# Attention weights laid out by quad, experts taking their places one by one, and each group's sum spread over five block steps

## The chip, the cores and the metric

One core of one Trainium2 chip runs the whole kernel. The metric is device time of one execution in microseconds. Engines: TensorE (PE; PEld is its weight load), VectorE (DVE), ScalarE (ACT), GpSimd (POOL) and SyncE (SP), each with its own instruction stream. They wait for one another only through semaphores, and each goes through its stream strictly in order.

## The reference, cut to what matters

One decoder layer on x [32, 128, 256] with a context of the same shape, all in float32:

```python
x = _layernorm(x + _L0_attn_ref(x, wq, wkv, wo, bo))          # 16 heads of 64, softmax over a window
x = _layernorm(x + _L0_xattn_ref(x, ctx, ctx, ...))           # 4 heads, matrix-LSTM form with decays
x = _layernorm(x + _L0_ffn_ref(x, ...))                       # 8 experts, the best 2 of each token
# _L0_ffn_ref
scores = softmax(flat @ router_weight.T + router_bias)
topk_vals, topk_idx = top_k(scores, 2)
gu = einsum('th,ehf->tef', flat, gate_up_proj) + gate_up_bias
act = (clip(gu[..., I:], -7, 7) + 1.0) * gate * sigmoid(1.702 * gate)   # gate = min(gu[..., :I], 7)
out = sum over the two chosen experts of weight * (act @ down_proj + down_bias)
```

There are 4096 tokens. The last line needs each token's two expert rows added to its row after the second layer, and then a layer norm over 256 columns.

## The kernel before, in words

Every matrix that TensorE takes is split into a high and a low part of a float32r type, and a product is three matmuls: high by high, high by low, low by high.

**Groups and slots.** The tokens are 8 groups of 4 sequences. Attention goes through 128 slots, 16 to a group: a slot is one quad of 4 heads for one sequence (`q, s = divmod(n % 16, 4)`). The second layer and the router of a group run 20 slots behind its attention, as small pieces at slots that are written out by hand: `phase(n)` gives group and place k, and `a`, `b`, `c` (TensorE), `w0`, `w1` (ScalarE), `d0`, `d1`, `d2` (VectorE) and `slot` (POOL) say which piece belongs where. Slots 128 to 160 hold only such pieces, for the last two groups.

**Experts.** The router writes each token's two (token, weight) pairs into a table in HBM (`list_pairs`: four indirect DMAs twice per group). When groups 0 to 5 are done, `block_lists(0)` on VectorE counts blocks and names each block's expert, `load_lists(0)` on POOL reads the table back, and 55 blocks of 128 rows are known; groups 6 and 7 give 23 more (`block_lists(1)`, `load_lists(1)`). A block is one step on all engines: POOL `put(i-2)` and `fetch(i+5)` (scatter of a finished block, gather of a later one), TensorE `project_up(i)`, `transpose_rows(i+2)`, `project_down(i-2)`, `transpose_act(i-1)`, ScalarE and VectorE what stands between them. `steps_after(n)` says which steps follow slot n: from slot 131 on 8 steps to 5 slots, and all that are left after slot 160.

**Expert weights.** SP loads an expert raw into one of three buffers (`load_expert`), ScalarE writes its high part (`raise_expert`, two instructions), POOL its low part (`lower_expert`, L678 and L681). Experts 0 and 1 have places of their own in the tile `wx`; experts 2 to 7 go where attention's weights, xT and wo lie, so `raise_expert` waits for the end of all projections (2 to 5) or of attention (6, 7). `EXPERT_SLOTS` says in which slot each one is done on ScalarE and POOL.

**Sums.** A group's result is two expert rows and y2 added and normed: SP `load_sums(g)` loads three tiles into one of 2 buffers, VectorE `combine(g)` adds twice (L1407, L1409) and takes moments (L1412, L1418), POOL `output_scales` works out scale and shift, ScalarE `output_norm` applies them (L956), SP stores (L550). `combined_after(i)` puts VectorE's, POOL's and ScalarE's part of group g at the end of the same step: 57, 60, ... 72 for groups 0 to 5, and 79, the last, for 6 and 7.

## Time and profile before

| what | value |
|---|---|
| median of 3 runs | 1256.03 us (1255.74 to 1256.33) |
| the profiled execution | 1255.63 us, its span 1253.9 us |
| TensorE matmul busy | 1056.1 us, 84% of the span |
| VectorE | 841.9 us, 67% |
| ScalarE | 653.4 us, 52% |
| POOL | 476.8 us, 38% |
| mean granted TensorE clock | 0.931 |
| HBM | 50.23 MB read, 18.95 MB written |

All rows are of one profiled execution; the span is from its first instruction to its last, and about 1.7 us of the execution's time lie outside it. Times in rows are us from the start of the span. "out<-in" names the tiles that an instruction writes and reads; in brackets stands how long the engine was idle before it and what ended that. A busy TensorE isn't TensorE at its peak. Means over the whole span mix stages with different limits, so the stages are read one by one.

### The profile page before, as it was taken

The numbers are of one execution on the slowest core, as the hardware profiler recorded it, in microseconds if no ns is written. First come the engines' busy times: TensorE is split into PE (matmuls) and PEld (weight loads), VectorE is DVE, ScalarE is ACT, GpSimd is POOL, SyncE is SP. The second block draws the span as 40 slices with busy tenths as digits, with TensorE's granted clock in tenths as the row PEclk, the third lists the DMA queues.
The fourth block names the chain that finished last, engine by engine and source line by source line (L and its number), as shares of the span: only waits on it lengthen the run. The fifth ranks groups of instructions, "written<-read, shape, count | busy, mean of one in ns | idle before, by whom it ended". The sixth has DMA issues, their size and how long they took to land.

```text
span 1253.9 us, 24266 instructions
## 1 busy us (share of the span) xinstructions
PE 1056.1 (84%) x7480; PEld 849.9 (68%) x7480; DVE 841.9 (67%) x3296; ACT 653.4 (52%) x2251; POOL 476.8 (38%) x606
## 2 busy tenths in 40 slices
PE   5999999999999999999999998438888787855570
PEld 4788777778778778777777776335667675744460
DVE  6676567678678768767867868735667475545652
ACT  2666665666676665666675666414444333323331
POOL 6200003404503513521521532765468656534441
PEclk9999999999999999999999998759998898877885
DMA  5001000111110110120110011211122222264515
GB/s 184 12 18 35 20 18 18 35 60 18 36 34 8 32 58 19 31 64 18 19 51 2 18 52 52 95 46 60 55 56 59 73 68 45 78 208 137 161 47 159
DMA packets 69412, 70.75 MB, mean 56 GB/s; under 512 B 23132, under 2 KB 62081, under 8 KB 69290
## 3 DMA queue, kind: packets, MB, share of 16 engines
q1 hardware_dynamic: 59594, 48.60, 13.3%
q0 software_dynamic: 9696, 20.61, 5.7%
q8 instruction: 66, 1.08, 0.4%
q14 instruction: 56, 0.46, 0.1%
HBM read 50.23 MB, written 18.95 MB: 55 GB/s over the span
## 4 chain that ended last, share of the span: by engine, by line
PE 58%; DVE 12%; POOL 11%; ACT 8%; issue 6%; DMA 4%; SPq 0%; DVEq 0%; ACTq 0%; POOLq 0%
PE proj_bank L1566 13%; PE acc L1815 6%; PE proj_bank L1578 6%; PE acc L1618 5%; PE score_bank L1592 4%; PE prob_bank L1630 4%; PE prob_bank L1602 4%; PE log_bank L1668 2%; ACT big L792 2%; PE proj_bank L1840 2%; POOL pair_out L708 1%; POOL big L703 1%; PE prob_bank L1840 1%; PE acc L1811 1%; PE small_bank L1737 1%
## 5 line engine op out<-in xcount | busy, mean ns | idle before, releaser
L1566 PE MATMUL proj_bank<-wx 128*128 128x512 f32 x768 | 213.9, 414 | 12.9 <-ACT big L778 9.5
L792 ACT ACTIVATE big<-big,neg_max 128x128 f32<-128x128 f32 x512 | 198.3, 391 | 15.4 <-DVE neg_max L1056 15.2
L1566 PEld LDWEIGHTS proj_bank<-wx 128*128 128x128 f32 x768 | 135.8, 190 | 52.7 <-ACT big L778 12.5
L771 ACT ACTIVATE big<-proj_bank 128x512 f32<-128x512 f32 x128 | 76.4, 597 | 153.2 <-PE proj_bank L1566 153.2
L669 POOL DMA_INDIRECT pair_table<-pair,place_i x64 | 63.3, 990 | 218.9 <-DVE place_i L1297 202.1
L1076 DVE COPY big<-prob_bank 128x512 f32<-128x512 f32 x128 | 88.0, 687 | 76.2 <-PE prob_bank L1602 75.9
L708 POOL DMA_INDIRECT pair_out<-big,output_of x78 | 80.0, 1026 | 121.1 <-ACT big L939 114.0
L921 ACT ACTIVATE eT_hi<-score_bank 128x256 fp32r<-128x256 f32 x78 | 29.9, 383 | 174.6 <-PE score_bank L1804 173.2
L1052 DVE CUSTOM_DVE_ANT_0 big<-score_bank,mask 128x128 f32<-128x128 f32 x512 | 117.7, 284 | 3.2 <-issue 2.9
L1578 PE MATMUL proj_bank<-wx 128*128 128x256 f32 x726 | 114.0, 293 | 2.8 <-ACT big L771 2.8
L1578 PEld LDWEIGHTS proj_bank<-wx 128*128 128x128 f32 x726 | 94.7, 191 | 10.5 <-ACT big L771 3.6
L792 ACT ACTIVATION_READ_ACCUMULATOR big<-big,neg_max 128x1 f32 x512 | 97.0, 189 | 0.0
L1069 DVE TENSOR_TENSOR big<-big,inv_denom 128x512 f32<-128x512 f32 x128 | 94.0, 734 | 4.4
L1815 PE MATMUL acc<-wx,eT_hi 128*128 x312 | 95.8, 434 | 0.0
L1592 PE MATMUL score_bank<-big 64*128 64x128 f32 x1024 | 92.1, 299 | 1.2 <-DVE row_max L1052 1.2
L1618 PE MATMUL acc<-wx,oT_hi 128*128 128x256 f32 x512 | 92.7, 303 | 0.0
L1804 PE MATMUL score_bank<-ident,big 128*128 128x128 f32 x156 | 33.9, 303 | 67.9 <-DVE eT_lo L1370 45.5
L1602 PE MATMUL prob_bank<-ident,big 128*128 128x128 f32 x512 | 79.1, 277 | 12.9 <-DVE oT_lo L1012 12.0
L1630 PE MATMUL prob_bank<-big 128*64 128x128 f32 x1024 | 84.8, 287 | 5.0 <-DVE big L1076 4.2
L703 POOL DMA_INDIRECT big<-y_rows,token_of x78 | 77.2, 989 | 27.2 <-issue 17.9
L1375 DVE TENSOR_SCALAR big<-acc 128x256 f32<-128x256 f32 x78 | 32.6, 418 | 76.5 <-PE acc L1815 76.3
L1592 PEld LDWEIGHTS score_bank<-big 64*128 64x128 f32 x1024 | 67.5, 187 | 23.5 <-issue 22.1
(287 smaller groups left out, 2434.7 us busy)
## 6 DMA issues: line engine op xcount, KB each, us to landing
early<-pair_out SPq DMA_DIRECT2D x16, 512.0 KB, 5.7
big<-in_x_dram SPq DMA_DIRECT2D x8, 512.0 KB, 3.9
x_res<-in_x_dram SPq DMA_DIRECT2D x8, 512.0 KB, 4.0
x_res<-in_ctx_dram SPq DMA_DIRECT2D x8, 512.0 KB, 6.5
early<-in_ctx_dram SPq DMA_DIRECT2D x32, 128.0 KB, 2.9
y_rows<-early SPq DMA_DIRECT2D x8, 512.0 KB, 3.1
early<-y_rows SPq DMA_DIRECT2D x8, 512.0 KB, 8.1
out_dram<-early SPq DMA_DIRECT2D x8, 512.0 KB, 3.0
```

What stands on the lines that cost most here:

```text
L703: pool.indirect_dma_start(x_buf(i), None, y2_rows[part_of_block(i)], bass.IndirectOffsetOnAxis(ap=token_of[:, i:i + 1], axis=0)).then_inc( ...
L708: pool.indirect_dma_start(pair_out, bass.IndirectOffsetOnAxis(ap=output_of[:, i:i + 1], axis=0), scaled_of(i), None).then_inc(out_stored[i ...
L792: act.activation(probs[:, k, h, :], probs[:, k, h, :], ACT.Exp, bias=neg_max[:, k, h:h + 1], scale=ATT_SCALE, accum_out=row_sum[:, k, h:h ...
L1052: dve.tensor_tensor_reduce(probs[:, k, h, :], score_bank[h % 2][:, (h // 2) * P:(h // 2 + 1) * P], mask[:], 1.0, MASKED, ALU.add, ALU.max, ...
L1069: dve.tensor_tensor(probs[:, k], probs[:, k], inv_denom[:].unsqueeze(2).to_broadcast([P, QH, P]), ALU.mult).then_inc(S["weights_ready"], 1)
L1566: last = pe.matmul(proj_bank[:], w[:, c, col:col + P], xT_[:, c, :], start=(k == 0), stop=(k == 3 * KC - 1))
L1578: last = pe.matmul(to[:, 0:QF], xT_[:, c, s * P:(s + 1) * P], w[:, c, col:col + QF], start=(k == 0), stop=(k == 3 * KC - 1))
L1592: last = pe.matmul(score_bank[h % 2][:, (h // 2) * P:(h // 2 + 1) * P], qkT[rows, q % 2, h // 2, toks], qkT[rows, q % 2, OC + h // 2, toks ...
L1602: last = pe.transpose(prob_bank[:, h * P:(h + 1) * P], probs[:, n % 2, h, :], ident[:])
L1618: last = pe.matmul(out_, oT[:, c, :], w[:, OC * q + c, :], start=(q == 0 and s % 2 == 0 and k == 0), stop=(q == QUADS - 1 and k == 3 * OC ...
L1630: last = pe.matmul(oT_bank[DH * (h % 2):DH * (h % 2 + 1), (h // 2) * P:(h // 2 + 1) * P], values[:, q % 2, s, h * DH:(h + 1) * DH], probsT ...
L1815: last = pe.matmul(up_bank[i % 2][:], xT(x_, i)[:, c * P:(c + 1) * P], wx[:, bass.ds(at_ + lo + c * 2 * FI, 2 * FI)], start=False, stop=(x ...
```

## The change

- **Layout.** `w_hi`, `w_lo`, `wo_hi` and `wo_lo` become lists, one part for each quad: quad q's query, key and value columns, high and low, fill exactly the place of expert 2 + q; xT and wo together those of experts 6 and 7. Wo is split in four pieces on VectorE and POOL, not in one.
- **Places taken one by one.** Expert 2 + q waits only for its quad's projections of the last group, expert 6 for all projections and quad 0's output, expert 7 for attention's end. Slots change from 124, 125, 127, 128, 129, 130 to 113, 117, 120, 124, 126, 129. Two raw buffers are left, and the second serves expert 6 alone. SP issues the loads of experts 3 and 4 inside its loop over groups.
- **Lists.** The second set of pair stores of a group moves one slot ahead (k = 11, not 12), `block_lists(0)` from slot 128 to 126. Steps begin after slot 130, not 131, at 7 to 5 slots, not 8 to 5. The second list is transposed and taken after step 49, not 51.
- **Sums.** `combine` is cut in three: `add_second`, `add_y2` and `sum_stats`, at the ends of three steps; `output_scales` comes one step later and `output_norm` one more. A group begins at steps 60, 63, ... 75 (groups 0 to 5), 80 and 83. Steps 80 to 87 hold nothing else. The first tile of a sum, which holds the result too, has 3 buffers; the other two have 2. y2 is loaded ahead of the pairs, and SP stores a group two places later in its queue.

The core of the diff (the other lines that index `w_hi`, `w_lo`, `wo_hi`, `wo_lo`, `listing` and `sums` change in the same way):

```diff
-EXPERT_SLOTS = ((0, 66), (1, 82), (2, 124), (3, 125), (4, 127), (5, 128), (6, 129), (7, 130))
-FIRST_STEP_SLOT = 131
+EXPERT_SLOTS = ((0, 66), (1, 82), (2, 113), (3, 117), (4, 120), (5, 124), (6, 126), (7, 129))
+FIRST_STEP_SLOT = 130
+NAME_SLOTS = ((0, SLOTS - 2), (1, ALL_SLOTS - 1))
 LIST_SLOTS = ((0, SLOTS), (1, ALL_SLOTS - 1))
-LIST_STEP = 51
+LIST_STEP = 49
+FIRST_SUM = FIRST_BLOCK[1] + 5
+SUM_STEPS = [FIRST_SUM + 3 * g for g in range(PARTS[0][1])]
+SUM_STEPS += [NB + 2 + 3 * k for k in range(GROUPS - PARTS[0][1])]
+ALL_STEPS = SUM_STEPS[-1] + 5
...
-    first = (n - FIRST_STEP_SLOT) * 8 // 5
-    return range(first, NB + 2 if n == ALL_SLOTS - 1 else (n + 1 - FIRST_STEP_SLOT) * 8 // 5)
-
-
-def combined_after(i):
-
-    first = FIRST_BLOCK[1] + 2
-    if i == NB + 1:
-        return range(PARTS[1][0], GROUPS)
-    g, r = divmod(i - first, 3)
-    return range(g, g + 1) if r == 0 and 0 <= g < PARTS[0][1] else range(0)
+    first = (n - FIRST_STEP_SLOT) * 7 // 5
+    return range(first, ALL_STEPS if n == ALL_SLOTS - 1 else (n + 1 - FIRST_STEP_SLOT) * 7 // 5)
+
+
+def sums_at(i, piece):
+
+    return [g for g in range(GROUPS) if SUM_STEPS[g] + piece == i]
...
-        w_hi = grid(wx, at, KC, 3 * INNER)
-        w_lo = grid(wx, at + KC * 3 * INNER, KC, 3 * INNER)
+        w_hi = [grid(wx, at + (2 * q) * KC * 3 * QF, KC, 3 * QF) for q in range(QUADS)]
+        w_lo = [grid(wx, at + (2 * q + 1) * KC * 3 * QF, KC, 3 * QF) for q in range(QUADS)]
         at += 2 * KC * 3 * INNER
         xT_hi = grid(wx, at, KC, GT)
         xT_lo = grid(wx, at + KC * GT, KC, GT)
         at += 2 * KC * GT
-        wo_hi = grid(wx, at, INNER // P, DM)
-        wo_lo = grid(wx, at + INNER * DM // P, INNER // P, DM)
+        wo_hi = [grid(wx, at + (2 * q) * OC * DM, OC, DM) for q in range(QUADS)]
+        wo_lo = [grid(wx, at + (2 * q + 1) * OC * DM, OC, DM) for q in range(QUADS)]
...
-        raws = [raw0, big[:, 0:WX], big[:, 5632:5632 + WX]]
-        RAW_OF = (0, 0, 0, 1, 0, 1, 0, 2)
+        raws = [raw0, big[:, 512:512 + WX]]
+        RAW_OF = (0, 0, 0, 0, 0, 0, 1, 0)
...
+        def listing(p):
+
+            at_ = (4096, 7168)[p]
+            return big[:, at_:at_ + 2 * P].rearrange("p (r k) -> p r k", k=2)
...
-        sums = [[grid(early, (3 * k + c) * GS * DM, GS, DM) for c in range(3)] for k in range(2)]
-        NR = len(sums)
+        NR = 2
+        NY = 3
+        first_sums = [grid(early, k * GS * DM, GS, DM) for k in range(NY)]
+        other_sums = [[grid(early, (NY + 2 * k + c) * GS * DM, GS, DM) for c in range(2)] for k in range(NR)]
+
+        def sums(g):
+            return first_sums[g % NY], *other_sums[g % NR]
...
-                if RAW_OF[e] == 2:
-                    sp.wait_ge(S["oT_done"], SLOTS)
...
                     load_context_rows(g - 1)
+                    if g == GROUPS - 1:
+                        load_expert(3)
                     load_context(g - 1)
                     sp.wait_ge(S["yc_done"], GS * g)
                     sp.dma_start(x_res[:], rows_of(x, g)).then_inc(S["xres_loaded"], 16)
                 if g == 1:
                     load_biases()
+                if g == GROUPS - 1:
+                    load_expert(4)
                 if g >= 2:
                     store_y2(g - 2)
                 if g == 2:
...
                     load_expert(1)
                 if g == 5:
                     load_expert(2)
-            load_expert(3)
-            load_expert(4)
             load_expert(5)
-            load_context_rows(GROUPS - 1)
             load_expert(6)
             load_expert(7)
+            load_context_rows(GROUPS - 1)
             load_context(GROUPS - 1)
             store_y2(GROUPS - 2)
             store_y2(GROUPS - 1)
 
-            def load_sums(g):
-                part = part_of_group(g)
+            def load_y2(g):
                 if g >= NR:
-                    sp.wait_ge(y_stored[g % NR], 16 * (g // NR))
+                    sp.wait_ge(S["sum_step"], 2 * (g - NR + 1))
                 elif g == 0:
                     sp.wait_ge(S["place_i_ready"], GROUPS)
+                    sp.wait_ge(S["blocks_named"], 4)
                     sp.wait_ge(S["y2_stored"], 16 * GROUPS)
+                sp.dma_start(sums(g)[2], y2_view(g)).then_inc(r_loaded[g % NR], 16)
+
+            def load_pairs(g):
+                part = part_of_group(g)
+                if g >= NY:
+                    sp.wait_ge(y_stored[g % NY], 16 * (g // NY))
                 if g == PARTS[part][0]:
                     for k in range(NV):
                         sp.wait_ge(out_stored[k], out_stores(k, FIRST_BLOCK[part] + PBLOCKS[part]))
                 for c in range(2):
-                    sp.dma_start(sums[g % NR][c], pair_out[c * TOKENS + g * GT:c * TOKENS + (g + 1) * GT, :]
+                    sp.dma_start(sums(g)[c], pair_out[c * TOKENS + g * GT:c * TOKENS + (g + 1) * GT, :]
                                  .rearrange("(s p) d -> p s d", p=P)).then_inc(r_loaded[g % NR], 16)
-                sp.dma_start(sums[g % NR][2], y2_view(g))\
-                    .then_inc(r_loaded[g % NR], 16)
-
-            for g in range(NR):
-                load_sums(g)
+
+            def store(g):
+                sp.wait_ge(S["y_done"], GS * (g + 1))
+                sp.dma_start(rows_of(out, g), sums(g)[0]).then_inc(y_stored[g % NY], 16)
+
             for g in range(GROUPS):
-                sp.wait_ge(S["y_done"], GS * (g + 1))
-                sp.dma_start(rows_of(out, g), sums[g % NR][0]).then_inc(y_stored[g % NR], 16)
-                if g + NR < GROUPS:
-                    load_sums(g + NR)
-            for k in range(NR):
-                sp.wait_ge(y_stored[k], 16 * len(range(k, GROUPS, NR)))
-
+                load_y2(g)
+                if g < PARTS[1][0]:
+                    load_pairs(g)
+                if g >= NR:
+                    store(g - NR)
+            for g in range(PARTS[1][0], GROUPS):
+                load_pairs(g)
+            for g in range(GROUPS - NR, GROUPS):
+                store(g)
+            for k in range(NY):
+                sp.wait_ge(y_stored[k], 16 * len(range(k, GROUPS, NY)))
...
+            for q in range(QUADS):
+                pool.wait_ge(S["wo_hi_ready"], q + 1)
+                pool.tensor_tensor(wo_lo[q], wo_raw[:, OC * q:OC * (q + 1), :], wo_hi[q].bitcast(F32), ALU.subtract)\
+                    .then_inc(S["wo_ready"], 1)
...
+                if p == 0:
+                    pool.wait_ge(S["oT_done"], SLOTS - GS)
...
+                if k in (10, 11) and is_group(j - 1):
+                    list_pairs(j - 1, k - 10)
...
-                if k in (10, 12) and is_group(j - 1):
-                    list_pairs(j - 1, (k - 10) // 2)
...
-                    for g in combined_after(i):
+                    for g in sums_at(i, 3):
                         output_scales(g)
...
-                    act.wait_ge(S["block_done"], SLOTS)
-                    act.wait_ge(S["v_done"], SLOTS)
-                if 6 <= e:
+                    last = SLOTS - UNITS + GS * min(e - 1, QUADS)
+                    act.wait_ge(S["block_done"], last)
+                    act.wait_ge(S["v_done"], last)
+                if e == 6:
+                    act.wait_ge(S["wo_done"], SLOTS - UNITS + GS)
+                if e == 7:
                     act.wait_ge(S["wo_done"], SLOTS)
                 act.activation(hi[:, 0:split], raw[:, 0:split], ACT.Copy).then_inc(S["ew_hi_ready"], 1)
...
-                    for c in combined_after(i):
+                    for c in sums_at(i, 4):
                         output_norm(c)
...
-            def combine(g):
-                r = sums[g % NR]
+            def add_second(g):
+                r = sums(g)
                 dve.wait_ge(r_loaded[g % NR], 48 * (g // NR + 1))
                 dve.tensor_tensor(r[0], r[0], r[1], ALU.add).then_inc(S["sum_step"], 1)
-                dve.wait_ge(S["sum_step"], 6 * g + 1)
+
+            def add_y2(g):
+                r = sums(g)
+                dve.wait_ge(S["sum_step"], 2 * g + 1)
                 dve.tensor_tensor(r[0], r[0], r[2], ALU.add).then_inc(S["sum_step"], 1)
-                dve.wait_ge(S["sum_step"], 6 * g + 2)
+
+            def sum_stats(g):
+                r = sums(g)
+                dve.wait_ge(S["sum_step"], 2 * g + 2)
                 for s in range(GS):
-                    dve.bn_stats(e_stats[:, s, :], r[0][:, s, :]).then_inc(S["sum_step"], 1)
-                dve.wait_ge(S["sum_step"], 6 * (g + 1))
+                    dve.bn_stats(e_stats[:, s, :], r[0][:, s, :]).then_inc(S["e_stats_ready"], 1)
+                dve.wait_ge(S["e_stats_ready"], GS * (g + 1))
                 stand_apart(dve, S["dve_passed"])
...
-            dve.tensor_copy(wo_hi, wo_raw).then_inc(S["wo_hi_ready"], 1)
+            for q in range(QUADS):
+                dve.tensor_copy(wo_hi[q], wo_raw[:, OC * q:OC * (q + 1), :]).then_inc(S["wo_hi_ready"], 1)
...
-                for p, m in LIST_SLOTS:
+                for p, m in NAME_SLOTS:
...
-                    for c in combined_after(i):
-                        combine(c)
+                    for c in sums_at(i, 0):
+                        add_second(c)
+                    for c in sums_at(i, 1):
+                        add_y2(c)
+                    for c in sums_at(i, 2):
+                        sum_stats(c)
```

## Rows read from the trace of the kernel before

**Rows 1.** Stages by windows: length, then each engine's busy us, clock, DMA share, GB/s.
```profile
800.00:835.00 35.00, 6.15 (x27) 4.56 (x27) 15.89 (x43) 6.88 (x15) 28.07 (x31) 0.51 0.22 73
835.00:1043.50 208.50, 174.87 (x988) 142.76 (x989) 130.31 (x415) 82.37 (x227) 121.46 (x136) 0.92 0.21 63
1043.50:1101.90 58.40, 45.79 (x240) 38.56 (x238) 31.99 (x97) 18.16 (x50) 33.90 (x35) 0.85 0.26 66
1101.90:1215.30 113.40, 67.00 (x324) 55.42 (x322) 65.43 (x170) 38.26 (x97) 44.95 (x58) 0.77 0.47 147
1215.30:1253.90 38.60, 5.35 (x35) 4.40 (x33) 12.01 (x29) 7.31 (x17) 7.32 (x12) 0.61 0.43 136
```

**Rows 2.** Timeline of TensorE: start, us, line, then idle before and releaser.
```profile
1093.17 0.48 PE L1811 MATMUL acc<-bias_rows,bias_sel 128*128 128x512 f32 x1
...
1096.06 0.48 PE L1811 MATMUL acc<-bias_rows,bias_sel 128*128 128x512 f32 x1
...
1117.45 0.66 PE L1804 MATMUL score_bank<-ident,big 128*128 128x128 f32 x2 [13.74 <-DVE eT_lo L1370]
...
1136.32 0.66 PE L1804 MATMUL score_bank<-ident,big 128*128 128x128 f32 x2 [5.96 <-DVE eT_lo L1370]
```

**Rows 3.** Timeline of VectorE: a step, and a sum within one.
```profile
1095.06 0.42 DVE L1375 TENSOR_SCALAR big<-acc 128x256 f32<-128x256 f32 x1 [0.62 <-PE acc L1815]
...
1126.79 1.22 DVE L1407 TENSOR_TENSOR early<-early 128x1024 f32<-128x1024 f32 x1
...
1131.14 0.39 DVE L1375 TENSOR_SCALAR big<-acc 128x256 f32<-128x256 f32 x1
```

**Rows 4.** Waits from 1102 to 1216 us: total us, times, longest.
```profile
ACT early L956 <- POOL e_shift L128: 49.6, 6, 14.7
...
PE score_bank L1804 <- DVE eT_lo L1370: 43.0, 6, 13.7
```

**Rows 5.** Chain of waits, once in each group of attention: start, us.
```profile
440.06 3.53 PE log_bank L1668 x8
...
540.13 3.53 PE log_bank L1668 x8
...
638.97 3.53 PE log_bank L1668 x8
```

**Rows 6.** Timeline of VectorE: the same line in the first and second list.
```profile
803.32 4.08 DVE L1343 TENSOR_SCALAR expert_of<-expert_of 128x55 f32<-128x55 f32 x1
...
1047.92 0.18 DVE L1343 TENSOR_SCALAR expert_of<-expert_of 128x23 f32<-128x23 f32 x1
```

**Rows 7.** Timeline of POOL ahead of step 0.
```profile
802.80 0.96 POOL L669 DMA_INDIRECT pair_table<-pair,place_i  x1 [0.30 <-issue]
...
810.96 0.98 POOL L689 DMA_INDIRECT big<-pair_table,source_i  x1 [3.62 <-DMA pair_table<-pair,place_i]
...
818.13 2.34 POOL L678 TENSOR_TENSOR wx<-raw,wx 128x1024 fp32r<-128x1024 f32 x1
...
821.65 2.35 POOL L678 TENSOR_TENSOR wx<-big,wx 128x1024 fp32r<-128x1024 f32 x1
...
829.50 1.09 POOL L703 DMA_INDIRECT big<-y_rows,token_of  x1 [0.17 <-issue]
```

**Rows 8.** Waits from 1043 to 1102 us.
```profile
PE score_bank L1804 <- DMA big<-y_rows,token_of: 10.7, 2, 5.8
...
POOL big L689 <- issue: 6.2, 1, 6.2
POOL big L703 <- DVE token_of L1365: 3.9, 1, 3.9
```

**Rows 9.** Chain of waits at the end: start, us.
```profile
1223.68 2.39 DMA pair_out<-big,output_of
...
1227.69 6.83 DMA out_dram<-early
...
1241.80 1.24 DVE early L1407
```

54 lines of the change are left out of this document (26 added, 28 removed).

## The prediction, made before the changed kernel was run

> **What bounds the kernel now.** I read the stages first, then the waits of the late stages, then each engine's timeline around the longest waits, and the chain last. Up to 800 us, in attention, TensorE is busy for 737 of 765 us and is the bound; what can be won there is little. Behind it lie 78 steps of the experts' blocks, and I cut that part where TensorE begins a step (its first matmul there is L1811). [rows 1] has five stages: the gap between attention and step 0, steps 0 to 46 among the last slots, 46 to 59, 59 to 77 with the sums of the first six groups, and the end. TensorE is busy in them for 6.2 of 35.0 us, 174.9 of 208.5, 45.8 of 58.4, 67.0 of 113.4 and 5.4 of 38.6. An undisturbed step takes 2.89 us from one L1811 to the next [rows 2], and there TensorE is the bound: VectorE waits 0.62 us in it and so works 2.27 [rows 3]. Eighteen such steps would be 52 us; those from 59 to 77 take 113.4. In them TensorE waits 43.0 us for VectorE's L1370, and ScalarE 49.6 us for POOL's shift [rows 4]: a sum goes from VectorE to POOL to ScalarE inside one step, ScalarE's next copy (L921, for L1370) stands behind its L956, and the loop stands still, 13.74 us the first time, with the loads, and about 6 each later time [rows 2]. A group thus takes some 17.7 us (L1811 of step 60 starts at 1120.8, that of step 75 at 1209.3, five groups).
>
> **Part 1: experts one by one.** Attention's quads free their places as the last group passes them, so experts 2, 3 and 4 are split in slots 113 to 120, no longer in 124 to 127; expert 5 comes at 124, 6 at 126, 7 at 129. What one costs among attention slots is shown by experts 0 and 1: the group with an expert took 100.07 us from one L1668 to the next, the one without 98.84 [rows 5]. So 1.2 each, 3.6 for the three that move to where TensorE is full; the other end is the blocked time below.
>
> Here VectorE stands still while POOL lowers: L1343 took 4.08 us at 803.3, and ended with POOL's L681, where the same line took 0.18 us later [rows 6]. The Trainium skill ("SBUF — State Buffer", Who interferes with whom) says that VectorE and GpSimd share a port pair that one of them holds for the whole instruction while the other blocks fully. By that rule six experts could take six whole lowerings from VectorE, 6 × 3.5 = 21 us; by [rows 5] they take 6 × 1.2 = 7, since TensorE had other work in the meantime.
>
> The gap before step 0 is a chain on POOL, which works 28.1 of its 35.0 us [rows 1]: the last store into pair_table is issued at 802.80, behind two lowered experts; the list load waits 3.62 us for it at 810.96; scales, heads and experts 6 and 7 follow; the first fetch goes out at 829.50 [rows 7]. After the change: place numbers about 1.8 us later (3.6 for the three experts, less half of what experts 2 and 3 took there from VectorE, some 3.6); four pair stores (1.27 each), expert 6 (3.5, one L678 to the next), four more, so the last at about 800. It lands 7.2 us later as now, the list load goes out at 808. From there now 18.5 us to the fetch; after it, without expert 6 (3.5) and one heads (4.2), and with VectorE's list still to take behind those heads, some 12.5 (the difference is 10.8; I add 1.7 for the take). Fetch at 820.5 for 829.5, step 0 at 826: **9 won** (bounds 0, if VectorE's list naming of 8 us, moved to slot 126, delays the last two attention slots by as much; 25, if only 10 of the 35 us stay). The naming costs about 4 us in slot 126 without POOL's lock, and is no longer in TensorE's way at 808; I set one against the other.
>
> **Part 2: 7 steps to 5 slots for 8 to 5.** By slot 160 42 steps are done, not 46. Four steps fewer take 4 × 2.89 = 11.6 off 208.4, but the chains of the slots lose cover (TensorE idles 33.6 us there [rows 1]): I add 4, and 3 for the heads of slot 131, now behind step 0 and its fetches. From step 0 to 42: **203.8** (bounds 197 and 211).
>
> **Part 3: the second list.** From 46 to 59 now 58.4, 20.7 above 13 × 2.89. POOL's list load waits 6.2 us for the pair stores, its fetch waits 3.9 for the lists, and TensorE waits 10.7 for rows [rows 8]. Afterwards the two sets of four pair stores stand in slots 158 and 159, ahead of the steps of 159, whose two puts and fetches (5 us of POOL) cover most of the landing, and lists are taken at step 49, before POOL's fetch of block 55 needs them. POOL is still 10 us behind by the two sets. I take half: 10 above 17 × 2.89 = **59.1** from 42 to 59 (bounds 49 and 70).
>
> **Part 4: the sums.** Same instructions, in five steps: VectorE L1407, L1409, L1412 with L1418 at the ends of three steps, POOL one later, ScalarE one later still; each asks for what was due a step before. A sum takes 4.35 us of VectorE, 1126.79 to 1131.14 [rows 3]. Three steps and a sum are 3 × 2.27 + 4.35 = 11.2 on VectorE, over the 8.7 of TensorE: VectorE becomes the bound at 3.72 a step. I add 0.2, as L956's 2.07 us stand ahead of a copy that L1370 needs. Steps 59 to 77: two at 2.89, sixteen at 3.9, **68.2** for 113.4. Below lies VectorE's own work, 65.4 in this stage [rows 1], above the old 113.4 if each hand-over still stops the loop. Transfers: the stage moved 147 GB/s at a share of 0.47 [rows 1]; the same bytes in 68 us are 245 GB/s at 0.78. A load is asked for when the store three groups back has landed, and is used about four steps (16 us) later; at the end of the kernel three loads beside a store took 7 us, from 1226.19 to the add at 1233.17. Behind the waiting VectorE instruction stands the whole step, so this cover counts.
>
> **Part 5: the end.** The last put goes out at 1223.68 and lands in 2.39. Group 7's loads now wait for the store of group 5, queued behind group 6's loads and itself 6.83 us long, and its first add starts at 1241.80, 12.1 before the end [rows 9]. With three buffers and y2 loaded early, both pairs of loads go out together: first add 7 us after the landing, as now, the second 4.4 later on VectorE: 11.5 + 12.1 = 23.6 after the landing, for 27.8 now. The last put comes some 10 us after step 77's start, 8.4 now, VectorE being behind: **36.0** for 38.6 (bounds 33 and 41).
>
> **At nothing.** The quads' layout keeps every matmul's shape. Wo in four pieces adds three small instructions on VectorE and POOL, 0.2 each by L1343's short run, at most 0.6 ahead of the first slot. SP's loads of experts 3 and 4 now stand ahead of the context and the y2 store; they wait for POOL at slots 113 and 117, while those need slots 116 and 119 anyway and are used from slot 126; were POOL four slots late, that cover would be gone and slot 126 would wait as long. SP's first y2 load waits for the naming of part 2, some 20 steps before its use.
>
> **The sum.** 826.1 + 203.8 + 59.1 + 68.2 + 36.0 = 1193.2 of span, against 1253.9. The profiled execution took 1255.63, 1.7 more than its span, and the median of the runs is 1256.03: **1195**, 61 less. A difference under 0.2% (2.5 us) couldn't be told from none.
>
> **The rivals.**
> - *Loads late.* SP's one queue holds a group's loads behind a store that waits for ScalarE. For it: stores have taken up to 6.83 us under load. Against it: three buffers. Were each group to wait 3 us, 18 more: 1213. Chance 0.15.
> - *The lock counts in full.* Six experts, each holding VectorE for 3.9 us (4.08 less 0.18) with nothing to cover it: 23 us for 3.6, 1214. For it: from slot 124 on TensorE has no projections left. Against it: [rows 5]. Chance 0.10. This is the case that the page named above would make if no work covered the lock.
> - *The gap closes.* The start wins 25, not 9: 1179. Against it, POOL's list chain. Chance 0.08.
> - *No change:* sums cost what they did and the start gives nothing; 0.02.
> - *Slower.* The pieces each stop the loop as one sum does now: a hand-over inside a step cost 17.7 − 8.7 = 9.0 us for a group; at five places of 3.5 each a group costs 8.7 + 17.5 = 26.2, 51 us more than now in six groups, less 15 won elsewhere: 1292. It decides from 20 us a group. Against it: each piece's input is a step old. Chance 0.04.
>
> My forecast has 0.61; its own range is 1180 to 1210. The range for all is 1171 to 1221, which takes in the late loads, the lock and the closed gap. Faster 0.94 (0.61 + 0.15 + 0.10 + 0.08), same 0.02, slower 0.04.
>
> **What would show it.** Step 0 near 826; gaps of 6 us before L1804 gone from steps 60 to 77 and VectorE without idle time there, starts 3.9 apart; no wait of L1407 for its loads but in the last two groups; L956 not waiting; L1407 of group 7 right behind group 6's moments. It is wrong if TensorE still stops at each sum, if attention's last group grows by over 10 us, or if L1407 waits for transfers.

## The result, and the profile after

The changed kernel took 1225.63 us (median of four runs, 1220.9 to 1229.38), the kernel before beside it 1256.18: a ratio of 0.9743, 95% interval 0.9697 to 0.9789. So it is 31 us faster (27 to 38), and 61 were forecast; the time lies 4.6 us above the range. The profiled execution took 1225.14 us, its span is 1223.2.

First the stages, by windows of the changed kernel with the cuts at the same places as in [rows 1]: up to step 0, steps 0 to 42 (the slots end there now), 42 to 59, 59 to 77, and the end. After the length come busy time and count of TensorE, its weight loads, VectorE, ScalarE and POOL, the granted clock, the DMA share and GB/s.

```profile
800.00:833.10 33.10, 12.29 (x72) 9.63 (x73) 17.57 (x66) 3.94 (x11) 22.86 (x29) 0.61 0.11 31
833.10:1044.40 211.30, 165.67 (x919) 135.06 (x924) 124.03 (x393) 79.34 (x219) 117.48 (x134) 0.88 0.19 57
1044.40:1110.70 66.30, 55.21 (x310) 47.08 (x309) 41.62 (x124) 24.61 (x68) 41.43 (x43) 0.90 0.36 83
1110.70:1183.80 73.10, 62.01 (x326) 50.16 (x324) 59.58 (x159) 33.09 (x87) 48.08 (x52) 0.93 0.71 220
1183.80:1223.20 39.40, 6.36 (x35) 5.13 (x32) 14.64 (x38) 11.31 (x25) 12.80 (x19) 0.57 0.42 133
```

The fourth row is the gain: 73.1 us for 113.4, at 220 GB/s for 147. Ahead of it nothing was won: step 59 begins at 1110.7, for 1101.9 in the kernel before [rows 1] and 1089.0 in the forecast. One execution of each doesn't size that loss, since three kernels of the experiments whose engines do the same as before up to there (sums_only, sums_scales, narrow_y2) begin step 59 at 1109.9 to 1111.6.

Step 0 begins at 833.1, 2 us earlier than before; the forecast was 826.1. But this execution was 5.6 us behind already at slot 112, ahead of the first slot whose work the change moves. These are the transposes of that slot's probabilities, before and after:

```profile
701.05 0.60 PE L1602 MATMUL prob_bank<-ident,big 128*128 128x128 f32 x4
```

```profile
706.61 0.60 PE L1641 MATMUL prob_bank<-ident,big 128*128 128x128 f32 x4
```

From there to step 0 it took 126.5 us for 134.0. That stretch took 126.5 to 129.1 in the four kernels with the start of the change (the changed one, no_sums, scales_first, rate_8) and 133.5 to 135.7 in the seven with the start of before, so the start by itself won some 6 us. From step 0 to 59 it took 277.7 us for 266.8: 277.7 to 280.8 in five kernels with these steps (the changed one, no_sums, scales_first, name_128, six_128), 266.8 to 272.6 in the four with the steps of before. There the loss is.

Next the timeline of all engines between attention and step 0, which answers to [rows 6, 7]: the naming of the lists (L1334 is its first instruction) beside the lowering of expert 6 (L701, L704), TensorE's last probabilities (L1641), the last pair store (L692), the list load (L714), the scales of attention's residual (L118), expert 7 and the first fetch (L728).

```profile
796.70 2.36 POOL L701 TENSOR_TENSOR wx<-big,wx 128x1024 fp32r<-128x1024 f32 x1
797.34 2.95 DVE L1334 TENSOR_TENSOR counts<-carry,start 128x8 f32<-128x8 f32 x1
798.99 1.27 POOL L704 TENSOR_TENSOR wx<-big,wx 128x512 fp32r<-128x512 f32 x1
804.24 0.96 POOL L692 DMA_INDIRECT pair_table<-pair,place_i  x1 [0.31 <-issue]
806.23 1.09 PE L1641 MATMUL prob_bank<-ident,big 128*128 128x128 f32 x4 [9.69 <-DVE oT_lo L1040]
810.01 1.06 POOL L714 DMA_INDIRECT big<-pair_table,source_i  x1 [0.21 <-issue]
816.30 0.20 POOL L118 TENSOR_TENSOR a_rstd<-a_mv,eps_all 128x4 f32<-128x4 f32 x1 [5.23 <-DVE a_mv L1070]
822.44 2.34 POOL L701 TENSOR_TENSOR wx<-raw,wx 128x1024 fp32r<-128x1024 f32 x1
827.48 1.09 POOL L728 DMA_INDIRECT big<-y_rows,token_of  x1 [1.48 <-DVE token_of L1390]
```

VectorE's subtraction of eight columns takes 2.95 us and ends with POOL's L704; TensorE waits 9.69 us ahead of attention's last slot, whose probabilities go out at 806.2 (at 792.2 before; from slot 112 on that is 99.6 us for 91.2). The list load no longer waits for its pair stores (0.21 for the 3.62 of [rows 7]), but POOL then waits 5.23 for moments that come out of the late last slot. What POOL saved, it waits for again.

The sums, which answer to [rows 2 to 4]: from the timeline one hand-over between steps 68 and 70, and then two rows of the waits from 1110.7 to 1183.8.

```profile
1146.03 1.22 DVE L1440 TENSOR_TENSOR early<-early 128x1024 f32<-128x1024 f32 x1
1146.32 0.98 POOL L126 TENSOR_TENSOR e_shift<-e_mv,e_rstd 128x4 f32<-128x4 f32 x1
...
1147.77 2.08 ACT L984 ACTIVATE early<-early,e_shift,e_rstd 128x256 f32<-128x256 f32 x4 [2.39 <-POOL e_shift L129]
...
1149.75 0.36 ACT L949 ACTIVATE eT_hi<-score_bank 128x256 fp32r<-128x256 f32 x1
...
1150.14 0.42 DVE L1398 TENSOR_TENSOR eT_lo<-score_bank,eT_hi 128x256 fp32r<-128x256 f32 x1 [2.23 <-ACT eT_hi L949]
...
1150.71 0.41 PE L1843 MATMUL score_bank<-ident,big 128*128 128x128 f32 x2 [1.32 <-DVE eT_lo L1398]
```

```profile
ACT early L984 <- POOL e_shift L129: 8.6, 4, 2.4
...
PE score_bank L1843 <- DVE eT_lo L1398: 3.5, 3, 1.3
```

The loop no longer stands still for a sum: TensorE's 43.0 us of waiting at that place are 3.5, ScalarE's 49.6 are 8.6. But one hand-over inside a step is left, POOL's shift to ScalarE's norm, and behind the norm the copy, VectorE and TensorE as before, smaller.

The second list, answering to [rows 8], by the waits from 1044.4 to 1110.7:

```profile
PE score_bank L1843 <- DMA big<-y_rows,token_of: 9.4, 2, 5.9
POOL big L714 <- DMA pair_table<-pair,place_i: 5.3, 1, 5.3
```

And the end, answering to [rows 9], by the timeline:

```profile
1194.02 1.06 POOL L733 DMA_INDIRECT pair_out<-big,output_of  x1 [0.42 <-issue]
...
1203.78 1.23 DVE L1435 TENSOR_TENSOR early<-early 128x1024 f32<-128x1024 f32 x1 [12.68 <-DMA early<-pair_out]
...
1208.15 1.19 DVE L1435 TENSOR_TENSOR early<-early 128x1024 f32<-128x1024 f32 x1
...
1212.24 2.07 ACT L984 ACTIVATE early<-early,e_shift,e_rstd 128x256 f32<-128x256 f32 x4 [16.53 <-POOL e_shift L129]
1214.34 0.38 DVE L1452 BATCH_NORM_AGGREGATE e_mv<-e_stats 128x2 f32<-128x6 f32 x4 [2.30 <-ACT early L984]
```

Both last groups are added back to back, as forecast, and then the moments of the second (L1452) wait 2.30 us until the norm of the first is done. VectorE's stream has this wait written in it, so that POOL's next scale and shift don't fall on those that the norm still reads.

### The profile page after: what moved, and what is told of

It is laid out like the page before. It is cut to its first block, busy times and chain, and to the rows that moved or that the text cites. A ratio compares the mean times of both kernels' runs of the same rounds, so it can differ in the third digit from the quotient of the medians.

```text
span 1223.2 us, 24246 instructions
## 1 busy us (share of the span) xinstructions
PE 1049.4 (86%) x7449; PEld 846.5 (69%) x7480; DVE 840.0 (69%) x3299; ACT 652.2 (53%) x2251; POOL 484.3 (40%) x609
## 4 chain that ended last, share of the span: by engine, by line
PE 57%; DVE 15%; ACT 10%; POOL 9%; issue 6%; DMA 3%; another core or an unknown queue 0%; DVEq 0%; ACTq 0%; POOLq 0%; SPq 0%
PE proj_bank L1605 13%; PE proj_bank L1617 6%; PE acc L1854 6%; PE acc L1657 5%; PE prob_bank L1669 4%; PE score_bank L1631 4%; PE prob_bank L1641 4%; PE log_bank L1707 2%; ACT big L817 2%; DMA big<-y_rows,token_of 1%; PE log_bank L1765 1%; PE prob_bank L1879 1%; PE acc L1850 1%; POOL pair_out L733 1%; PE small_bank L1776 1%
## 5 line engine op out<-in xcount | busy, mean ns | idle before, releaser
L692 POOL DMA_INDIRECT pair_table<-pair,place_i x64 | 62.8, 982 | 224.9 <-DVE place_i L1325 207.4
L733 POOL DMA_INDIRECT pair_out<-big,output_of x78 | 83.0, 1064 | 110.0 <-ACT big L967 103.8
L1641 PE MATMUL prob_bank<-ident,big 128*128 128x128 f32 x512 | 79.6, 279 | 23.5 <-DVE oT_lo L1040 22.5
L1641 PEld LDWEIGHTS prob_bank<-ident,big 128*128 128x128 f32 x512 | 59.7, 144 | 41.5 <-DVE big L1097 27.1
L728 POOL DMA_INDIRECT big<-y_rows,token_of x78 | 77.3, 991 | 24.8 <-issue 16.6
```

The source lines that it names most:

```text
L733: pool.indirect_dma_start(pair_out, bass.IndirectOffsetOnAxis(ap=output_of[:, i:i + 1], axis=0), scaled_of(i), None).then_inc(out_stored[i ...
L1641: last = pe.transpose(prob_bank[:, h * P:(h + 1) * P], probs[:, n % 2, h, :], ident[:])
```

## The experiments

Eighteen kernels in three questions: which part of the change won and lost, what sets the sums, and what the parts ahead of the sums do. The chips differ (the kernel before took 1256 us beside the changed one, 1258 to 1262 beside the others), so kernels are compared by their ratio to it. Stage times are of one profiled execution each. Executions of one kernel differ by up to 14 us, the longest at the lowest mean granted clock: the six of sums_scales took from 1205.6 us (0.945) to 1219.5 (0.934), and that last one is its profiled one. So a difference of a few us between two stages counts only where a row of its own, or several kernels, show it.

```
kernel          median    ratio, 95% interval         step 0   step 59   59-77   end
before          1256.2    1                            835.1    1101.9   113.5   38.5
changed         1225.6    0.9743  0.9697-0.9789        833.1    1110.7    73.0   39.4
no_sums         1265.6    1.0054  1.0035-1.0073        829.8    1110.6   112.2   39.5
sums_only       1215.2    0.9658  0.9623-0.9692        838.5    1111.1    72.0   39.4
scales_first    1223.5    0.9698  0.9659-0.9738        832.7    1113.5    70.0   38.2
sums_scales     1210.4    0.9603  0.9575-0.9632        839.7    1111.6    68.6   37.5
narrow_y2       1209.5    0.9592  0.9556-0.9627        837.6    1109.9    67.3   35.1
name_128        1225.6    0.9724  0.9694-0.9755        831.9    1112.3    74.0   39.1
six_128         1226.8    0.9742  0.9711-0.9772        830.8    1109.8    74.1   39.7
rate_8          1219.8    0.9691  0.9666-0.9716        829.5    1102.5    71.9   38.8
sums_53         1217.7    0.9674  0.9640-0.9709        836.8    1111.0    72.8   38.9
sums_75         1219.5    0.9692  0.9664-0.9721        839.2    1107.2    71.9   38.8
pairs_11        1216.9    0.9663  0.9640-0.9685        837.7    1108.5    69.0   38.1
slots_alone     1219.5    (one execution)              928.9    1112.3    67.0   38.4
alone_46        1212.9    0.9632  0.9594-0.9671        924.2    1102.9    68.1   38.0
rate_1          1225.4    0.9712  0.9680-0.9744        838.3    1116.7    67.1   41.3
experts_early   1209.9    0.9602  0.9572-0.9632        834.0    1102.2    66.2   38.5
early_75        1213.4    0.9620  0.9587-0.9652        836.5    1104.0    66.9   39.0
early_pairs     1218.5    0.9672  0.9640-0.9704        838.3    1110.2    67.9   37.6
early_130       1223.4    0.9703  0.9671-0.9735        830.0    1112.3    68.3   37.5
```

### Which part won

**sums_only** is the kernel before with the sums of the change; **no_sums** is the change with the sums of before.

> The kernel before with the spread sums and three result buffers alone: experts, weight layout, pair stores, naming and the 8-to-5 rate stay as before. Theory: the whole gain is in the sums (steps 59 to 77 went from 113.4 to 73.1 us in the changed kernel's trace), and the rest loses, since step 59 began 8.9 us later than before. Then this kernel beats the changed one: step 59 near 1102, steps 59 to 77 in 73, the end in 39, about 1216. Rival: the sums need the rest of the change (steps fed later, lists earlier); then 59 to 77 takes longer here and the time is 1226 or more.

> The changed kernel with the sums as before (one step, two buffers): experts one by one, layout, pair stores, naming and the 7-to-5 rate alone. Theory that the rest loses: step 59 near 1111 as in the changed kernel, steps 59 to 77 in 113 as before, about 1264 against 1256. Rival, the working of the prediction (parts 1 to 3 win 13): 1243.

Both went with the theory that all of the gain is the sums and the rest loses. The sums alone win 3.42%, 43 us (39 to 48); the rest alone costs 0.54%, 6.8 us (4.4 to 9.2). The difference, 36, lies in the interval of what the whole change gave (27 to 38). Beside the spread sums the rest costs more: the changed kernel lies 0.85 points above sums_only, 11 us. The spreading, the third buffer and y2's earlier load are one edit here and weren't run apart.

### What sets the sums

**scales_first**, on the changed kernel:

```
-                    step(i)
                     for g in sums_at(i, 3):
                         output_scales(g)
+                    step(i)
```

> The changed kernel with POOL's root and shift of a sum ahead of the put and the fetch of their step, not behind them. Theory: the sums still have a hand-over inside a step, ScalarE waits 2.4 us a group for POOL's shift and VectorE then waits for ScalarE's copy; with the shift earlier steps 59 to 77 take 67 to 69 for 73.1, the time is about 1221. Rival: POOL's small instructions are as late anyway, since they are slowed beside VectorE's adds (0.80 us for 0.19), and the put is late instead: 73 or more, 1226 or more.

Steps 59 to 77 took 70.0 for 73.1, between the theory and its rival, and the ratio fell by 0.45 points, inside the intervals. **sums_scales**, the same edit on sums_only, shows it again:

> The spread sums alone on the kernel before, and POOL's root and shift ahead of its put and fetch. Theory: both gains add, 1215.2 less some 3: 1212. Rival: no more than the spread sums alone, 1215.

1210.4, 0.55 points below sums_only, 68.6 for 72.0. Each pair of intervals overlaps; that both bases moved alike speaks for some 5 us, but doesn't show it. ScalarE's wait for POOL's shift is no longer among the waits of either. **narrow_y2** takes work from VectorE (on sums_scales) by leaving out all but 8 of 256 columns of y2:

```
-                dve.tensor_tensor(r[0], r[0], r[2], ALU.add).then_inc(S["sum_step"], 1)
+                dve.tensor_tensor(r[0][:, :, 0:8], r[0][:, :, 0:8], r[2][:, :, 0:8], ALU.add).then_inc(S["sum_step"], 1)
```

> The spread sums with POOL's scales first, where the second addition of a sum (y2) covers 8 of 256 columns only, so that most of y2 is left out of the output and VectorE has some 1.1 us less for each group. Theory that VectorE is the bound of steps 59 to 77: six groups less 1.1 each, 62 for 68.6 us there. Rival: hand-overs or loads set that stage: 67 to 69.

The stage took 67.3, not 62. Its windows, sums_scales first and narrow_y2 below:

```profile
1111.60:1180.20 68.60, 60.12 (x325) 48.38 (x324) 58.94 (x159) 32.63 (x86) 46.76 (x54) 0.95 0.74 232
```

```profile
1109.90:1177.20 67.30, 59.78 (x325) 47.74 (x323) 54.65 (x159) 32.88 (x87) 46.22 (x54) 0.97 0.74 236
```

VectorE has 4.3 us less to do and the stage is 1.3 shorter, at a clock of 0.97 for 0.95. VectorE is not the bound. TensorE's matmuls cover 60 of 68 us there, and its waits for rows are 5.1 and 3.8 us; what makes 18 steps take 68 us that take 52 undisturbed stays open.

### The start

**name_128** moves the first naming from slot 126 back to 128 (`NAME_SLOTS = ((0, SLOTS), ...)`), **six_128** also splits expert 6 in 128.

> The changed kernel with the first naming of the lists moved back from slot 126 to slot 128. Theory: VectorE's naming beside the lowering of expert 6 holds up the last transposes of attention (TensorE waited 9.7 us there) and through them the residual's moments for which POOL waits 5.2; without it step 0 begins at 825 to 828 for 833.1, and the time is 1218 to 1221. Rival: the list load only waits for the naming instead; step 0 at 833 or later, 1226.

> The changed kernel with expert 6 split in slot 128 instead of 126 and the naming in 128 too. Theory: POOL's lowering of expert 6 holds VectorE before attention's last slot (TensorE's gap before that slot was 9.7 us in the changed kernel and 6.4 with the naming alone moved); then the last slot's transposes come at 794 to 797 for 806.2, but the step stage ends where it did, since its slots set it: step 42 still near 1044 to 1048, the time 1222 to 1228. Rival: the start is worth its time: step 0 and step 42 come 5 or more earlier, 1220 or less.

Attention's last probabilities came 98.5 and 94.0 us after slot 112's, for 99.6 to 102.2 in the kernels with both in slot 126. So the naming delays them by 1 to 4 us and expert 6 by 4.5. The time didn't follow: 0.9724 and 0.9742 for 0.9743. In name_128 the list load waits 6.39 us for the naming instead, as its rival had it, though step 0 came at 831.9; for six_128 the theory held. **experts_early** is sums_scales with the early experts, the layout and the early naming, all else as before:

> The spread sums with POOL's scales first and of the rest of the change only the experts one by one, the layout by quad and the early naming; pair stores, 8 to 5 and the first step in slot 131 as before. Theory: splitting experts earlier is worth little, because attention's last slot is late by some 9 us beside expert 6 and what POOL saves there it waits for again; step 0 begins 1 to 4 us earlier, 1207 to 1211 for 1210.4. Rival, the prediction's part 1: step 0 begins 9 earlier and the time falls by as much, 1202. Third: the last slot's delay counts in full and it is slower than 1214.

1209.9, 0.9602 for 0.9603: the early experts give and cost nothing that the intervals (0.3 points to each side) would show. From slot 112 on, its last probabilities take 102.2 us (91.1 in sums_scales), its step 0 132.5 (135.5): 3 us won, as the theory had it. **early_130** adds only the first step in slot 130:

```
-FIRST_STEP_SLOT = 131
+FIRST_STEP_SLOT = 130
```

> The same kernel with the first step in slot 130 for 131 (8 to 5 as before, so one or two steps more by the last slot), and nothing else. Theory: step 0 begins 2 to 3 us earlier, the head's work of slot 131 goes behind its fetches and comes 6 to 10 later, and the time is the same or longer: 1209 to 1214. Rival, the prediction's part 1: every microsecond by which step 0 is earlier counts: 1205 to 1208.

Step 0 begins 4 us earlier, and the kernel is slower by 1.0 point, 13 us, more than the theory had. POOL's timeline shows what was bought with what: L668 begins the head's work of slot 131, L728 is the first fetch, L714 the second list's load. First experts_early, then early_130.

```profile
824.10 0.62 POOL L668 TENSOR_TENSOR early<-early,h_mv 128x256 f32<-128x256 f32 x1 [0.71 <-DVE h_mv L1223]
828.44 1.09 POOL L728 DMA_INDIRECT big<-y_rows,token_of  x1 [0.17 <-issue]
...
1055.02 0.96 POOL L692 DMA_INDIRECT pair_table<-pair,place_i  x1 [0.30 <-issue]
1062.24 1.21 POOL L714 DMA_INDIRECT big<-pair_table,source_i  x1 [6.25 <-issue]
```

```profile
824.38 1.08 POOL L728 DMA_INDIRECT big<-y_rows,token_of  x1 [1.48 <-DVE token_of L1390]
...
831.76 0.62 POOL L668 TENSOR_TENSOR early<-early,h_mv 128x256 f32<-128x256 f32 x1
...
1070.88 0.96 POOL L692 DMA_INDIRECT pair_table<-pair,place_i  x1 [0.30 <-issue]
1079.63 1.20 POOL L714 DMA_INDIRECT big<-pair_table,source_i  x1 [7.79 <-DMA pair_table<-pair,place_i]
```

The first fetch is 4.1 us earlier and the head's work, now behind six fetches, 7.7 later: step 0 didn't come earlier by less waiting, it overtook a slot's work. The slots stay behind by as much, as TensorE's gate products of the next group show (experts_early, then early_130):

```profile
853.10 3.60 PE L1707 MATMUL log_bank<-early,gate_w 128*8 128x512 f32 x8 [1.11 <-ACT early L830]
```

```profile
860.78 3.60 PE L1707 MATMUL log_bank<-early,gate_w 128*8 128x512 f32 x8 [1.11 <-ACT early L830]
```

At the other end two more steps stand ahead of slot 160 (48 for 46), its pair stores go out 16 us later, the list 17, and step 52 begins 15.3 us after step 51 (5.1 in experts_early). The edit moves both ends at once, and how the 13 us are shared between them isn't shown. Two more steps ahead of slot 160 cost nothing clear of noise where the start was left alone (sums_53, below).

### Rate and second list

**rate_8** is the changed kernel at 8 steps to 5 slots, the list taken after step 51; **sums_53** and **sums_75** are sums_only at 5 to 3 and at 7 to 5, **early_75** is experts_early at 7 to 5.

> The changed kernel with 8 steps to 5 slots from slot 130 instead of 7, so that 46 steps and not 42 are done by the last slot (second list taken after step 51). Theory: the chains of the slots themselves fill the interleaved stage and steps hide in it (in the four kernels with 7 to 5 step 42 began at 1044 to 1048 whether step 0 began at 829.8 or 833.1). Then step 46 begins at 1044 to 1048 here, four steps of 2.89 less follow, and the time is 1212 to 1216 for the changed kernel's 1225.6. Rival, the prediction's working: TensorE's steps set that stage, step 46 begins some 11 us later, and nothing is won: 1224 or more.

> The spread sums alone on the kernel before, with 5 steps to 3 slots from slot 131 for 8 to 5: 46 steps ahead of the last slot's for 44. Theory that steps hide in the slots: the end of the interleaved stage stays within 2 us, two steps fewer follow, 1209 to 1211. Rival: POOL's and TensorE's queues are full at 8 to 5, the slots grow by as much: 1215.

> The spread sums alone on the kernel before, with 7 steps to 5 slots from slot 131 for 8 to 5, and nothing of the experts, naming or pair stores. Theory: the slower rate is what costs; a slot waits for POOL, which is behind by the steps' puts and fetches whatever the rate, and five steps fewer as cover win it nothing, so the slots end within some 4 us of where they did and those steps come behind: 1222 to 1228 for 1215. Rival, that TensorE's steps set the stage: 1213 to 1216.

> The kernel with spread sums, scales first and early experts (1209.9, ratio 0.9602), with 7 steps to 5 slots for 8 to 5 from slot 131 and nothing else of the rest. Theory that the rate costs: a step among the slots costs less there than behind them (the gaps of the slots are filled), so five steps moved behind bring 4 to 7 more: 1214 to 1217, 0.964 to 0.966. Rival, the prediction's view that the steps cost their 2.89 wherever they stand: 1209 to 1211.

These expectations count steps ahead of slot 159 (but for the 42 of the first); ahead of the last slot, 160, it is 48 for 42 in rate_8, 48 for 46 in sums_53 and 40 for 46 in sums_75 and early_75. 8 to 5 wins 0.5 points in the changed kernel (6 us, half of what the theory had, and the intervals just overlap; step 46 came at 1051.7, between the two forecasts), and 7 to 5 costs 0.34 and 0.18 on the others, 5 to 3 costs 0.16, all inside the intervals. The theories of sums_53 (1209 to 1211) and sums_75 (1222 to 1228) both missed, and early_75 lies between its theory and its rival. The rate is worth little by itself.

**slots_alone** puts the first step into slot 159 (sums_scales), **alone_46** takes the second list there after step 46, **rate_1** is sums_scales with one step to a slot and the list after step 46.

> All 78 steps behind the last slot (first step slot 159 for 131), so that slots 131 to 158 run with no steps among them. Theory: these slots are a chain of waits of their own, of 100 us or more with TensorE mostly idle, of which the steps fill the gaps; 44 steps of 2.89 (127) and the chain together would be 230 or more where 203 to 208 were measured. Rival: the chain is short, 60 us or less, and the stage is TensorE's and POOL's work with little hidden.

> As the kernel with all steps behind the slots (1219.5 in one execution), the second list taken after step 46 for 51, so that it lies well ahead of its use. Theory: the 3.8 us of stall left at steps 52 to 54 go: 1214 to 1216. Rival: 1219.

> The spread sums with POOL's scales first on the kernel before (1210.4), but one step to a slot for 8 to 5, so that 28 steps and not 44 are done by the last slot; second list taken after step 46. Theory: slots and steps add up (with no step among the slots step 59 began at 1112.3, with 44 at 1111.6), and the one thing that the rate changes is how many steps are left to cover the second list; with 31 of them its stall goes from 21 us to 5 or so, less what little overlap is lost: 1198 to 1203. Rival: fewer steps among the slots lose as much cover as the stall gives: 1208 to 1213.

The chain theory of slots_alone nearly met its first half (the slots by themselves take some 94 us, TensorE busy for 40). But a kernel that hides no step at all, alone_46, takes 1212.9 (its theory had 1214 to 1216), 0.3 points more than sums_scales and inside the intervals. Here are its windows, the slots and steps 0 to 59, and then those of experts_early, steps 0 to 46 among slots and 46 to 59:

```profile
830.00:924.20 94.20, 40.25 (x168) 24.94 (x170) 29.57 (x145) 19.12 (x47) 42.10 (x58) 0.55 0.11 21
924.20:1102.90 178.70, 174.01 (x1049) 151.26 (x1049) 133.94 (x373) 83.45 (x232) 113.42 (x117) 0.98 0.28 87
```

```profile
834.00:1043.90 209.90, 176.74 (x985) 144.22 (x989) 131.13 (x416) 82.33 (x227) 121.72 (x136) 0.91 0.21 62
1043.90:1102.20 58.30, 45.73 (x239) 38.47 (x237) 32.95 (x100) 18.84 (x52) 33.85 (x35) 0.85 0.28 76
```

46 steps at 2.89 and 94 us of slots are 227. The 94 us begin where POOL is done with slot 131; in experts_early that is at its first fetch, 828.4, which is 5.6 ahead of step 0, so 215.4 us stand against the 227: the interleaving hides some 12 us of 133. The second list then costs 58.3 − 13 × 2.89 = 20.7 over plain steps, where alone_46 has 178.7 − 59 × 2.89 = 8.2 over all 59. So what the interleaving wins is about what its second list loses: from that point to step 59 it is 272.9 us in alone_46 and 273.8 in experts_early. rate_1 has the worst of both and refutes its theory: it is slower by 1.1 points, hides 3 (29 × 2.89 + 94, less the 174.9 us from its first fetch to step 29), and its list still stalls for 21 us (steps of 10.7, 4.6, 9.1 and 4.6 from 30 to 34, of 5.1 and 4.4 to 48). The stall doesn't depend on how many steps are left; it is POOL, which waits at the list load (6.1 us in rate_1) with the puts and fetches behind it. In alone_46 nearly all of these come after it. The Trainium skill ("Perfetto Trace Analysis", Optimization Strategy) says that interleaving stretches bound by different engines may help; here it gave 0.3%, inside the intervals.

**pairs_11** (on sums_scales) and **early_pairs** (on experts_early) move the pair stores alone (the lines taken out stood below the head's work, behind `layer_scales`):

```
+                if k in (10, 11) and is_group(j - 1):
+                    list_pairs(j - 1, k - 10)
                 if k in (11, 13, 15) and is_group(j):
                     heads(j, (k - 11) // 2)
...
-                if k in (10, 12) and is_group(j - 1):
-                    list_pairs(j - 1, (k - 10) // 2)
```

> The spread sums and POOL's scales ahead of its put, on the kernel before, with both sets of pair stores moved ahead as in the changed kernel (positions 10 and 11 of a group, ahead of the head's work). Theory: the second list's stall was 17 us over 2.89 a step in the changed kernel and 21 before, so this part of the change is good by itself: 1206 for 1210.4. Rival: the stores move ahead of the head's work that attention waits for, and give it back: 1210 or more.

> The same kernel with both sets of pair stores moved to positions 10 and 11 of a group, ahead of the head's work, and nothing else. Theory: the second list's stall shrinks by 3 to 4 us, and the head's work of slots 127, 143 behind four more stores gives it back with more: 1212 to 1217. Rival, the prediction's part 3: 1202 to 1206.

Slower by 0.6 and 0.7 points, 8 us. Steps 44 to 59 took 60.7 and 61.1 for 64.2, so the second list did win 3 us; the slots lost more. VectorE's longest wait for the head's work around step 22, in the waits of experts_early and then of early_pairs:

```profile
DVE l_stats L1228 <- POOL early L676: 3.2, 1, 3.2
```

```profile
DVE l_stats L1228 <- POOL early L676: 8.2, 1, 8.2
```

The head's work stands behind four more stores, VectorE behind the head's work, and the whole step behind VectorE: step 22 comes 14.1 us after step 21 for 8.9. The changed kernel has the same wait (8.09 us at 942.57) and its 13.6 at step 21.

The three edits (first step in slot 130, earlier stores, 7 to 5) don't add up: alone they cost 13, 9 and 2 us on experts_early, together 12 (scales_first against it, 0.9698 for 0.9602). rate_8 shows one reason: with the pair stores in slot 159, not 160, steps 46 to 59 took 50.8, where early_130 took 62.8. Slot 130 with 7 to 5, or with the earlier stores and POOL's scales first, wasn't run by itself, so how the 12 are shared out among them stays open.

The fastest versions run, sums_scales and experts_early, take 0.960 of the time of before, 1.4 points less than the changed kernel.

## Why the prediction was wrong

**The step that failed** is the gain of parts 1 to 3, ahead of the sums. They were to bring step 59 from 1101.9 to 1089.0, 13 won; it came at 1110.7, and no_sums, which has these parts without the sums, costs 6.8 us. That is some 20 us of the 30 missed. Up to step 0 some 6 were won for 9; parts 2 and 3 are the rest, which were to take 262.9 us from step 0 to 59 and took 277.7. The other 8 or so are sizes in parts 4 and 5.

- **Part 1, "9 won" at step 0.** The estimate for three experts (3.6 us) was about right: from slot 112's probabilities to slot 126's it is 87 to 91 us for 85.7. Missed is that expert 6 and the naming, the naming set against POOL's freedom, both hold VectorE just ahead of attention's last slot: counted from slot 112 it came 8.5 to 11.1 us later than before with both in slot 126, 2.8 with neither (six_128). The list load came at 810.0 for the 808 worked out, but behind it POOL waits 5.23 for moments that this slot delays. The larger mistake is one of kind: step 0 was taken as the clock of what follows. Part of what was won there is an overtaking: step 0 and its fetches now stand ahead of slot 131's work. I charged 3 us for that in part 2; early_130 shows it, with the later list, at 13.
- **Part 2, 203.8 us for steps 0 to 42.** It took 211.3, and up to 215.2 in four other kernels with these steps. Some 5 us of the miss lie in the 208.5 that the sum began with: steps 0 to 46 took 213.5 to 214.1 in the three other kernels that have them as before. Four steps fewer were taken off at 2.89 each, as if steps among slots cost TensorE's time and slots were free below it. The runs show neither extreme: the interleaving hides some 12 us in all, so a step moved behind the slots costs nearly what it saves, and the slots' waits for POOL stay. early_pairs names one of them, the four stores ahead of the head's work, which part 3 moved and which part 2 should have charged. That some of the cover would be lost was in the sum, at 4 us.
- **Part 3, 59.1 for 42 to 59.** 66.3; 17.2 above plain steps where I took 10. The direction was right (20.7 before) and early_pairs confirms the 3 us; the stores in slot 159 are not covered by two puts and fetches, since POOL still waits 5.3 at the list load.
- **Part 4, 68.2.** 73.1; the mechanism "each piece asks for what was due a step before" held but for one piece. L984 was not to wait, and waited 8.6, because POOL's shift stands behind a put and a fetch and beside VectorE's adds. With that order mended the stage took 66.2 to 70.0. That VectorE is the bound is not borne out (narrow_y2); the 68.2 was near the time for a reason that the runs don't support.
- **Part 5, 36.0.** 39.4. Last put 10.2 us after step 77, landing 2.51, loads 6.7, second group 4.4 later: all as worked out. Left out was that the second group's moments wait 2.30 for the first's norm, and POOL's root beside VectorE's adds took 3.1 us for 1.24.
- **The rivals.** No load kept a sum waiting ahead of the end, and the sums didn't stop the loop five times. The nearest was the lock, told as 23 us over six experts: it came at one place, the last slot. With experts_early at 0.9602 that cost is not in the end time. None of them had the parts 1 to 3 losing by the order on POOL, so the range, made from them, was too narrow.

## What to carry to other kernels

Moving work earlier in an in-order queue is only a gain if what it passes isn't awaited: before pricing an earlier start, list what now stands behind it on each engine and who waits for that (here six fetches passed a head's work that a whole slot waits for). Price an interleaved stage by three sums, its two kinds of work by themselves and together, before taking anything off it per step; here the overlap was 12 us of 133. And run each part of a bundled change alone: the sums won 43 us, and the parts that came with them gave back 7, beside the spread sums 11.

## What the runs showed of the hardware

Beside a large instruction of the other, a small one of VectorE or POOL lasted until the large one ended. L1334, a subtraction of eight columns, took 2.95 us and ended, at 800.29, with POOL's L704 at 800.26; the other way round POOL's four-column L126 took 0.98 us and ended with VectorE's L1440 at 1147.3. Over the stage, before and after, by groups of instructions (busy us, mean ns):

```profile
L125 POOL TENSOR_TENSOR e_shift<-e_mv,e_rstd 128x4 f32<-128x4 f32 x6 | 1.2, 192 | 0.5
```

```profile
L126 POOL TENSOR_TENSOR e_shift<-e_mv,e_rstd 128x4 f32<-128x4 f32 x4 | 3.2, 804 | 0.3
```

The Trainium skill ("SBUF — State Buffer", Who interferes with whom) says that a VectorE instruction with two inputs from SBUF contends with a POOL instruction that reads there, and that whichever began first keeps the other out. POOL's L126 agrees: L1440 began at 1146.03, ahead of it (1146.32). VectorE's L1334 agrees in part: L701 began ahead of it, but L704 1.65 us after it, and it ended only with L704. Spreading the sums moved VectorE's adds beside POOL's scales, so this cost is the change's own.

TensorE's mean granted clock (its two levels, 2.4 and 1.2 GHz, read as 1 and 0.5) was 0.55 while the slots ran by themselves in alone_46, with TensorE busy for 40 of 94 us, and 0.98 in the plain steps behind them, busy for 174 of 179; in experts_early it was 0.91 among the slots and 0.85 behind them, to step 59. That the plain steps ran at the upper level nearly throughout may be a part of why a kernel without any interleaving is nearly as fast; it wasn't tried by itself.
